# Attention value product on four query tiles at a time, with transposed probabilities kept in one buffer

## The diff under test

A value product now covers four query tiles, so each of its matmuls has 512 columns and there are half as many of them; a step does a quarter of a product (four matmuls) and not half of a smaller one. `pt_hi` and `pt_lo` keep their size but are one buffer: the eight blocks of a new tile go into the eight blocks that the quarter just done has read, so the layout alternates between products (`written`, `moving`, `transposed`). The values lag the scores by seven steps and no longer by five. In most steps the values now come ahead of the transposes on TensorE; only a step that begins a product and has no side work transposes first. ScalarE does its side work and the copy of a product ahead of its copies of transposed tiles, and side work is put in other steps. The last product is split in two halves of 256 columns with a bank each. The semaphore `pv_done`, once per product, becomes `pv_quarters`, once per quarter; the waits in the parts that are not shown (loads of the next head, the sum of two heads' outputs) are changed to match.

```diff
...
 SPB = H * SPH
-CPH = NT // 2
+CPH = NT // 4
 CPB = H * CPH
-CW = 2 * P
+CW = 4 * P
 HALF = SEQ // 2
...
 TIE = 1e-6 / (GROUP - 1)
-T_LAG, PV_LAG = 3, 5
+T_LAG, PV_LAG = 3, 7
...
         inv_sum = sb("inv_sum", [P, 4])
-        pt_hi = sb("pt_hi", [P, 2, NT, CW], F32R)
-        pt_lo = sb("pt_lo", [P, 2, NT, CW], F32R)
+        pt_hi = sb("pt_hi", [P, 4 * NT, P], F32R)
+        pt_lo = sb("pt_lo", [P, 4 * NT, P], F32R)
         arena = sb("arena", [P, 8 * SEQ])
...
-        SUM = {(1, 2): "s0", (1, 4): "s1"}
+        SUM = {(1, 3): "s0", (1, 7): "s1"}
         QK = {(0, 3): "q0", (0, 5): "q1", (0, 7): "k0", (1, 1): "k1"}
...
         SWITCH = {(0, 0): "x0", (0, 1): "x1", (0, 2): "q0", (0, 3): "q1", (0, 5): "k0", (0, 7): "k1",
-                  (1, 0): "v0", (1, 1): "v1", (1, 3): "v2", (1, 5): "v3", (1, 6): "v4", (1, 7): "v5", **SUM}
-        AGAIN = {(0, 0): "v6", (0, 1): "v7", **MID}
-        LAST = {**SUM, (1, 3): "t0", (1, 5): "t1", (1, 7): "l0"}
+                  (1, 1): "v0", (1, 2): "v1", (1, 4): "v2", (1, 5): "v3", (1, 6): "v4", **SUM}
+        AGAIN = {(0, 0): "v5", (0, 1): "v6", (0, 2): "v7", **MID}
+        LAST = {(1, 3): "s0", (1, 4): "t0", (1, 5): "s1", (1, 6): "t1", (1, 7): "l0"}
         PAIR_WORK = [FIRST, MID, MID, SWITCH, AGAIN, MID, MID, LAST, {}]
...
+        LAST_VALUE_BANKS = (PV_BANK, TRANS)
+        def written(pt, t, a):
+            c, s = t // 4 % 2, t % 4
+            if c == 0:
+                return pt[:, :, :].rearrange("p (j s u) c -> p j s u c", s=4, u=2)[:, 2 * a:2 * a + 2, s, :, :]
+            first = NT * s + 4 * a
+            return pt[:, first:first + 4, :]
+        def moving(pt, c, j, first=0, end=4):
+            if c == 0:
+                return pt[:, :, :].rearrange("p (j s u) c -> p j s u c", s=4, u=2)[:, j // 2, first:end, j % 2, :]
+            return pt[:, :, :].rearrange("p (s j) c -> p s j c", s=4)[:, first:end, j, :]
+        def transposed(t, bank):
+            if t // 4 % 2 == 0:
+                return ps[:, bank, :].rearrange("p (j u c) -> p j u c", u=2, c=P)
+            return ps[:, bank, :].rearrange("p (j c) -> p j c", c=P)
...
                 if quarter == 0:
-                    pe.wait_ge(lo_done, 4 * chunk + 4)
+                    pe.wait_ge(lo_done, 8 * chunk + 8)
                     if not begins:
...
                     for src in (pt_hi, pt_lo):
-                        ins = pe.matmul(ps[:, PV_BANK, 0:CW], v_slot[:, slot, jt, :], src[:, c_local % 2, jt, :],
+                        ins = pe.matmul(ps[:, PV_BANK, :], v_slot[:, slot, jt, :], moving(src, c_local, jt),
                                         start=jt == 0 and src is pt_hi, stop=jt == NT - 1 and src is pt_lo)
-                if quarter == 3:
-                    ins.then_inc(pv_done, 1)
+                ins.then_inc(pv_quarters, 1)
+            def last_values(h):
+                pe.wait_ge(lo_done, 2 * (B * SPB - 2 + 2 * h))
+                if h == 0:
+                    pe.wait_ge(o_done, B * CPB - 1)
+                for jt in range(NT):
+                    for src in (pt_hi, pt_lo):
+                        ins = pe.matmul(ps[:, LAST_VALUE_BANKS[h], 0:2 * P], v_slot[:, 1, jt, :],
+                                        moving(src, 1, jt, 2 * h, 2 * h + 2),
+                                        start=jt == 0 and src is pt_hi, stop=jt == NT - 1 and src is pt_lo)
+                ins.then_inc(pv_quarters, 1)
...
                 fresh = pair.i == 0 and k == 0
-                tr = not (fresh and t < T_LAG) and not (drain and t >= T_LAG)
-                late = t - PV_LAG - (t % 2 == 0)
-                pv = not (fresh and late < 0) and not (drain and late >= 0)
-                c_local = late // 2 % CPH
-                chunk = pair.chunk0 + k * CPH + late // 2
+                tr = not (fresh and t < T_LAG)
+                late = t - PV_LAG
+                pv = not (fresh and late < 0)
+                c_local, quarter = late // 4 % CPH, late % 4
                 slot = k if late >= 0 else 1 - k
+                values_first = pv and (quarter > 0 or (k, t) in pair.work)
                 if fresh and t == T_LAG:
                     pe.wait_ge(v_lo_done, 12)
-                for half in range(2):
-                    if tr:
+                def all_transposes():
+                    for half in range(2):
                         transposes(n, t, half, transposes_bank(t, half, drain),
                                    (fresh and t == T_LAG) or (drain and t > 0))
+                if tr and not values_first:
+                    all_transposes()
                 if fresh and t < 4:
...
                 work(pair, k, t)
-                for half in range(2):
-                    if pv:
-                        values(chunk, c_local, slot, pair.slot_loads, half + (2 if t % 2 == 0 else 0),
-                               fresh and t == PV_LAG, pair.i == 0 and (k, late) >= (0, 0))
+                if pv:
+                    values(pair.chunk0 + k * CPH + late // 4, c_local, slot, pair.slot_loads, quarter,
+                           fresh and t == PV_LAG, pair.i == 0)
+                if tr and values_first:
+                    all_transposes()
...
                 else:
-                    pe.wait_ge(o_done, B * CPB - (2 if c == 0 else 0))
+                    pe.wait_ge(o_done, B * CPB - 1 if c == 0 else B * CPB + 1)
                 return project_output(o_slot[:, head, :], wo_last[:, head, :], c, WORK, head)
...
             last_output(0, 0)
+            last_values(0)
             last_output(1, 0).then_inc(work_mm, 1)
-            for t in range(T_LAG, PV_LAG):
-                lagging(drain, 0, t, drain=True)
+            last_values(1)
             last_output(0, 1)
...
                 fresh = pair.i == 0 and k == 0
-                idle = (fresh and t < T_LAG) or (drain and t >= T_LAG)
+                if fresh and t < T_LAG:
+                    return
                 m_local = (t - T_LAG) % SPH
                 for a in range(2):
-                    if idle:
-                        break
                     act.wait_ge(pt_ready, 2 * (n - T_LAG) + a + 1)
-                    if a == 0 and not (fresh and t - T_LAG < 4):
-                        act.wait_ge(pv_done, pair.chunk0 + k * CPH + (t - T_LAG) // 2 - 1)
-                    dst = pt_hi[:, m_local // 2 % 2, 4 * a:4 * a + 4, (m_local % 2) * P:(m_local % 2 + 1) * P]
-                    act.activation(dst, ps[:, transposes_bank(t, a, drain), :].rearrange("p (j c) -> p j c", c=P),
+                    if a == 0 and not (fresh and t < PV_LAG):
+                        act.wait_ge(pv_quarters, 4 * (pair.chunk0 + k * CPH) + t - 6)
+                    act.activation(written(pt_hi, m_local, a), transposed(m_local, transposes_bank(t, a, drain)),
                                    ACT.Copy).then_inc(hi_done, 1)
-            def output(pair, k, t, drain=False):
-                c_local = (t - PV_LAG - 1) // 2
-                if t % 2 or (pair.i == 0 and k == 0 and c_local < 0) or (drain and c_local >= 0):
+            def output(pair, k, t):
+                if t % 4 != 2 or (pair.i == 0 and k == 0):
                     return
-                slot = k if c_local >= 0 else 1 - k
-                cols = slice((c_local % CPH) * CW, (c_local % CPH + 1) * CW)
-                act.wait_ge(pv_done, pair.chunk0 + k * CPH + c_local + 1)
-                if c_local % CPH == 0 and pair.i > 0:
-                    act.wait_ge(o_moved[slot], 32 * pair.index)
-                act.activation(o_slot[:, slot, cols], ps[:, PV_BANK, 0:CW], ACT.Copy).then_inc(o_done, 1)
+                c_local = t // 4
+                act.wait_ge(pv_quarters, 4 * (pair.chunk0 + k * CPH + c_local - 1))
+                if k == 1 and c_local == 0 and pair.i > 0:
+                    act.wait_ge(o_moved[0], 32 * pair.index)
+                act.activation(o_slot[:, 1 - k, c_local * CW:(c_local + 1) * CW], ps[:, PV_BANK, :], ACT.Copy
+                               ).then_inc(o_done, 1)
+            def last_values(h):
+                act.wait_ge(pv_quarters, 4 * (B * CPB - 1) + h + 1)
+                act.activation(o_slot[:, 1, CW + 2 * h * P:CW + 2 * (h + 1) * P], ps[:, LAST_VALUE_BANKS[h], 0:2 * P],
+                               ACT.Copy).then_inc(o_done, 1)
...
                     for t in range(SPH):
-                        lagging(pair, k, t)
                         first = pair.i == 0 and k == 0 and t < 4
                         if first:
+                            lagging(pair, k, t)
                             first_values(t)
                             exponentials(pair, k, t)
-                        work(pair, k, t)
-                        output(pair, k, t)
-                        if not first:
+                            work(pair, k, t)
+                        else:
+                            work(pair, k, t)
+                            output(pair, k, t)
+                            lagging(pair, k, t)
```

(28 more changed lines are left out.)

## The program it belongs to

```python
qkv = x @ Wq.T
q, k, v = (heads(q), heads(k), heads(v))
dots = jnp.einsum('bhid,bhjd->bhij', q, k) * jnp.exp(temperature)
dots = jnp.where(eye, NEG_MAX, dots)
attn = jax.nn.softmax(dots, axis=-1)
out = jnp.einsum('bhij,bhjd->bhid', attn, v)
out = out.transpose(0, 2, 1, 3).reshape(b, n, HEADS * DIM_HEAD)
return out @ Wo.T + b_out
```

## Baseline

| | |
|---|---|
| median of 3 runs | 489.73 us (489.54 to 490.1) |
| the profiled execution, its own time | 490.32 us |
| its span in the trace | 488.3 us |
| TensorE (PE) busy | 469.7 us, 96% of the span |
| VectorE (DVE) busy | 419.1 us, 86% |
| ScalarE (ACT) busy | 362.3 us, 74% |
| GpSimd (POOL) busy | 303.0 us, 62% |
| chain that ended last | PE 88%, DVE 6%; value matmuls (L711) 24%, transposes (L695) 21%, scores (L677, L678) 22% |
| value matmuls, 128x256 | 512 with `pt_hi`, 512 with `pt_lo` |
| copies of the finished products (ACT L1098) | 64 of 128x256, mean 385 ns |

### Its profile

One profiled execution on the slowest core, in us unless ns is written; L12 is line 12 of the kernel. 1 busy time (PEld: TensorE's weight loads), 2 busy tenths in 40 slices (PEclk: granted clock), 3 DMA queues, 4 the chain that ended last, 5 costly groups with the idle time before them and its releaser, 6 DMA issues.

```text
span 488.3 us, 11397 instructions
## 1 busy us (share of the span) xinstructions
PE 469.7 (96%) x3844; PEld 404.9 (83%) x3844; DVE 419.1 (86%) x706; ACT 362.3 (74%) x687; POOL 303.0 (62%) x363
## 2 busy tenths in 40 slices
PE   2989999999999999999999999999999999999897
PEld 2955788888998898888788898889888988889686
DVE  5369989988998899799988899889988999987766
ACT  1258788887788778886888778877887887784563
POOL 2104697888758875875558866886688666843400
DMA  6500009730963097343543295319531963000003
GB/s 234 222 1 0 2 11 191 156 88 11 208 137 86 11 196 151 86 84 61 116 98 87 52 200 106 86 43 202 113 86 32 199 125 86 1 1 3 3 4 87
DMA packets 29484, 44.78 MB, mean 92 GB/s; under 512 B 3200, under 2 KB 21120, under 8 KB 29184
## 3 DMA queue, kind: packets, MB, share of 16 engines
q1 hardware_dynamic: 28320, 43.95, 38.8%
q10 hardware_dynamic: 1120, 0.27, 0.3%
HBM read 6.46 MB, written 1.05 MB: 15 GB/s over the span
## 4 chain that ended last, share of the span: by engine, by line
PE 88%; DVE 6%; DMA 2%; ACT 2%; POOL 1%; issue 1%; SPq 0%; POOLq 0%; DVEq 0%; ACTq 0%
PE ps L711 24%; PE ps L695 21%; PE ps L677 11%; PE ps L678 11%; PE ps L618 5%; PE ps L755 3%; PE ps L613 2%; DMA arena<-in_wqkv_rows 2%; PE ps L900 2%; PE ps L878 2%; DVE pt_lo L1426 1%; DVE neg_max L1442 1%; PE ps L588 1%; PE ps L624 1%; PE ps L867 1%
## 5 line engine op out<-in xcount | busy, mean ns | idle before, releaser
L1426 DVE TENSOR_TENSOR pt_lo<-ps,pt_hi 128x512 fp32r<-128x512 f32 x256 | 163.6, 681 | 1.6 <-ACT pt_hi L1085 1.6
L1442 DVE TENSOR_REDUCE neg_max<-ps 128x1 f32<-128x1024 f32 x128 | 156.6, 1223 | 9.0 <-PE ps L682 5.2
L1085 ACT ACTIVATE pt_hi<-ps 128x512 fp32r<-128x512 f32 x256 | 138.9, 596 | 31.6 <-PE ps L695 31.5
L447 POOL TENSOR_SCALAR probs<-probs,inv_sum 128x1024 f32<-128x1024 f32 x128 | 143.9, 1124 | 26.7 <-POOL inv_sum L444 26.7
L711 PE MATMUL ps<-pt_hi,v_slot 128*128 128x256 f32 x512 | 149.9, 324 | 0.0
L1105 ACT ACTIVATE probs<-ps,neg_max 128x1024 f32<-128x1024 f32 x128 | 142.4, 1113 | 4.5 <-DVE neg_max L1442 2.3
L695 PE MATMUL ps<-ident,probs 128*128 128x128 f32 x1024 | 133.0, 273 | 1.1 <-DVE pt_lo L1426 0.5
L695 PEld LDWEIGHTS ps<-ident,probs 128*128 128x128 f32 x1024 | 117.0, 140 | 15.0 <-DVE v_all L1343 0.7
L711 PE MATMUL ps<-pt_lo,v_slot 128*128 128x256 f32 x512 | 127.7, 282 | 0.0
L444 POOL TENSOR_TENSOR inv_sum<-row_sum,powers 128x1 f32<-128x1 f32 x128 | 70.4, 550 | 82.4 <-ACT probs L1105 82.4
L711 PEld LDWEIGHTS ps<-pt_hi,v_slot 128*128 128x128 f32 x512 | 96.8, 189 | 9.7 <-issue 9.7
(11 more groups left out here) (146 smaller groups left out, 395.9 us busy)
## 6 DMA issues: line engine op xcount, KB each, us to landing
q_st<-arena SPq DMA_DIRECT2D x28, 256.0 KB, 3.7
k_hi<-arena SPq DMA_DIRECT2D x28, 256.0 KB, 5.1
k_lo<-arena SPq DMA_DIRECT2D x28, 256.0 KB, 5.2
v_slot<-v_all SPq DMA_DIRECT2D x14, 512.0 KB, 3.9
arena<-arena SPq DMA_DIRECT2D x28, 256.0 KB, 4.8
f_sb<-in_f SPq DMA_DIRECT2D x2, 1024.0 KB, 10.3
x<-in_tok SPq DMA_DIRECT2D x2, 512.0 KB, 7.6
w_slot<-in_w_pairs SPq DMA_DIRECT2D x8, 128.0 KB, 2.0
```

The lines of the kernel that those rows point to most:

```text
L447: pool.tensor_scalar(probs[:, t % 4, :], probs[:, t % 4, :], inv_sum[:, t % 4:t % 4 + 1], 1.0, ALU.mult, ALU.mult).then_inc(norm_done, 1)
L1085: act.activation(dst, ps[:, transposes_bank(t, a, drain), :].rearrange("p (j c) -> p j c", c=P), ACT.Copy).then_inc(hi_done, 1)
L1426: dve.tensor_tensor(pt_lo[at], ps[:, transposes_bank(t, a, drain), :].rearrange("p (j c) -> p j c", c=P), pt_hi[at].bitcast(F32), ALU.subt ...
L1442: dve.tensor_reduce(neg_max[:, t % 4:t % 4 + 1], ps[:, SCORES + 2 * (t % 2):SCORES + 2 * (t % 2) + 2, :].rearrange("p a c -> p (a c)"), AX ...
```

## On the chip

Slower: a run takes 9.0% more time than it did.

The changed kernel takes 534.33 us (534.09 to 534.87, 4 runs) against 489.92 us: a ratio of 1.0902, with a 95% interval of 1.0876 to 1.0929. It is slower by 44.4 us. The profiled execution took 534.46 us, with a span of 532.4 us.

The account below looks back on a forecast made before the run. The prediction took TensorE to bound the kernel where the change acts. From 489.73 us it took 3.4 us for fewer, wider value matmuls and added 0.8 us for new waits: 487.1 us, range 485.0 to 490.4 us.

Parts of the forecast that it names:

- TensorE sets the pace, so the distance between starts counts: Middle stretch: TensorE busy in all 60.00 us at full clock, VectorE 53.52, ScalarE 48.95, so distance between matmul starts counts.
- Half as many matmuls of 512 columns, 0.233 us and not 2 x 0.120 us, 3.4 us in all: Value matmuls on TensorE: 1,024 x 0.120 = 122.9 us become 512 x 0.233 = 119.5 us, 3.4 us less.
- The changes of order move work without adding any: Order on TensorE: the few changes move work and add none; no time was put on them as work.
- Steps with side work let VectorE catch up: VectorE needs 2.81 us per plain step at a distance of 2.76 us; only steps with side work let it catch up.
- Tiles reach ScalarE and VectorE 0.93 us later, worth 0.8 us in all: Values ahead of transposes: transposed tiles come about 0.93 us later in the step; 0.8 us off the gain for such waits.
- The worst case named, beginnings of products waiting 0.2 to 0.3 us each: All 32 beginnings of products wait for VectorE's subtraction of the previous step, some 8 us in all, giving 494 us.

## Review

### Why the prediction was wrong

The forecast was 487.1 us in a range of 485.0 to 490.4 us; the kernel takes 534.33 us, 44.4 us more than before.

**The main cause is the order of the step.** In most steps (one for each tile of 128 queries) the value matmuls, and side work with them, now come ahead of the transposes. With this order alone put into the old kernel, narrow matmuls and two buffers kept, the time was 535.58 us against 489.61 us beside it. The transposes come 0.9 us later in a plain step, one without side work, and 1.8 us later in one with side work, and behind them stands everything that frees a resource: ScalarE's copy, VectorE's two subtractions, then VectorE's read of the side-work bank. In the changed kernel it acts in three places:

- *A closed loop through the side-work bank.* Projection, values, transposes, copy, subtractions, read of the bank, next projection: 5.17 us, where a step with side work took 3.61 us. Ten steps run at it, which makes about 16 us. With VectorE's read of projected values moved ahead of its subtractions the steps behind such a read fell to 3.6 us, but for one that also waits for a sum (4.58 us), and the time to 524.52 us; with side work behind the transposes all ten fell, to 3.6 us or below where no product begins and to 4.10 to 4.15 us where one does, and the time to 516.61 us. The Trainium skill ("Perfetto Trace Analysis", Optimizing Tensor Performance) says that independent groups of matmuls should rotate through PSUM banks, so that emptying one overlaps the next group; the side work has one bank, and the trace shows what that costs once the emptying comes late. A second bank was not tried.
- *A late sum on GpSimd.* An exponential stands behind the copies on ScalarE and so moved back as well, and with it GpSimd's division, which needs it; and the change also put the sum of two heads' outputs one step later, behind another tile's division. The output projection in step 3 of the second head then waits up to 1.91 us, 10.8 us in all, and in two of four like pairs TensorE ran on at the lower clock, 1.6 us more each. With only the sum back at its old step, which gives it three steps and not two until it is needed, the kernel took 519.88 us, 14.5 us less. With the order alone in the old kernel, and the sum where it had been, the same wait was 4.3 us in all, so part of this is the order's and part the later step's. What the later step costs in the old order was not tried.
- *Beginnings of products.* They wait for the low part of a tile that was transposed late in the step before: 3.94 to 4.03 us for step 3 of the first head in pairs 1, 2, 5 and 6, where 3.61 us were needed. Without the late sum these pairs lose only 0.6 to 1.0 us each.

**The single buffer is what ties the order down.** With the transposes put first again, all else as changed, the kernel took 614.66 us and a plain step about 3.6 us and not 2.73 us: ScalarE's copy of a tile must wait for the values of the same step, VectorE's subtraction for the copy, and the next transposes for the subtraction. A mixed order is no way out either. With side work behind the transposes, the sum at its old step, and the transposes first only where a product begins, it still took 510.27 us. There two sets of transposes follow each other with only the scores between them, and TensorE waits 0.6 to 0.9 us in each such step for VectorE to empty their banks. This second wait is not the single buffer's, as the old kernel with its two buffers has it too with the new order.

Point by point:

- *TensorE sets the pace, so the distance between starts counts.* Right before the change; but it was taken to stay true after it. TensorE's idle time went from nothing to 4.5 and 10.5 us in two stretches of 60 us in the middle.
- *Half as many matmuls of 512 columns, 0.233 us and not 2 x 0.120 us, 3.4 us in all.* The size was right: four value matmuls start 0.233 us apart, and a plain step fell from 2.76 to 2.73 us, which is 0.03 us x 128 = 3.8 us if every step had it. The Trainium skill ("Perfetto Trace Analysis", Optimizing Tensor Performance) says that larger matmuls are more efficient than smaller ones. By these steps that holds here, and is worth 0.7% of the time; it is drowned.
- *The changes of order move work without adding any.* This is the step that failed. The new order adds no work, but by itself it added 46.0 us to the old kernel: I counted TensorE's columns and did not follow what the transposes release, in the steps with side work above all.
- *Steps with side work let VectorE catch up.* The opposite came out. I took VectorE's busy time (2.81 us in a step of 2.76 us) for its limit, and so looked at plain steps, which run at 2.73 us; the side-work steps, with 3.61 us of TensorE and 2.81 + 0.74 = 3.55 us of VectorE work, became the slow ones because their pieces no longer overlap.
- *Tiles reach ScalarE and VectorE 0.93 us later, worth 0.8 us in all.* The delay was right for a plain step, but side work adds its own 0.85 us ahead of the transposes, and the waits cost some 48 us (44.4 us and the 3.4 us gained), not 0.8 us.
- *The worst case named, beginnings of products waiting 0.2 to 0.3 us each.* It happens, at 0.35 to 0.4 us in two of four beginnings of a pair, and explains a few us of the 44; the loop and the late sum were not seen.

Not settled: pairs 0 and 7 lose 7.7 us together. Pair 7 has steps of 4.70 us behind steps with side work, which fell to 3.31 us with side work behind the transposes, so the loop is in them too. The other 2.0 us lie behind the start of the last step: from there to the end it is 54.1 us, and was 51.9 us. With the new order alone in the old kernel it is 54.2 us, so the last product's two halves are not needed to explain it; which waits make it up was not looked at.

### What to carry to other kernels

When the order of an engine's work changes, follow what each piece releases on the other engines, and add up the loop back to the next use of the same bank or buffer; do it for the fullest step, not for the plain one. Whether an engine at 96% busy stays so hangs on slack that the busy shares don't show: here 0.9 us between a bank's release and its next use was all there was. Keep one order in all steps or count what lies between two uses of a bank where the order changes: here it was only the scores, 0.93 us. Writing in place into blocks that were just read saves a second buffer, and pays with an order that leaves little freedom.

### What the runs showed of the hardware

- A gap of 1.91 us on TensorE was followed by a granted clock of 0.59 over 4.20 us in one pair of heads and by none below 1.00 in another, in the same execution; each such stretch costs 1.6 us.
- The first 512-column score matmul behind the transposes takes 0.31 us to the next start, and behind other matmuls of its kind 0.23 us; before the change the first value matmul behind the transposes had this extra 0.08 us (0.20 us where 0.12 us are usual). It went with the place behind the transposes, and the order did not remove it.
- The layout of the transposed tiles costs nothing on any engine here. Before, ScalarE and VectorE wrote them in runs of 128 columns with gaps, at 596 and 681 ns; after, half of the tiles are written in runs of 256 columns with gaps and half in one run of 512, and the copy takes 597 ns and the subtraction 684 to 685 ns in the mean of either kind. The value matmuls now read four runs of 128 columns, 256 or 1,024 columns apart, and start 0.234 us apart in either case, as the scores do, which read 512 columns in one run.
